# Merging the local attention heads and the quantised feed-forward into one software-pipelined stage

## The diff under test

One block for both sublayers.

The local heads and the feed-forward now stand in one block with one list of steps. The feed-forward of a sequence starts 23 steps after that sequence's first pair of heads, and one hidden tile is done in each of 6 of its 8 steps, for 256 tokens instead of 512. The turning of the normalised x is done per sequence inside the steps, and the weights are converted at step 20. PSUM is shared out anew: the transposed scores have two banks in place of four, the context one in place of two, and each exponential is split in two. Silu is made of a hyperbolic tangent, with 0.5 and the scales folded into the next product, which gives VectorE one operation more per tile; the low part of the hidden tile goes from VectorE to GpSimd. The scales are loaded ahead of the codes. In the mixture, the sums of the last SUMS sequences are loaded into the place of the tile ring, and no longer wait for an earlier sequence.

```diff
+
+        def second_sum(b):
+
+            if b >= NSEQ - SUMS:
+                return extra[:, b % SUMS, :], extra_in[b % SUMS], 32
+            return second[:, b % SUMS, :], sums_in[b % SUMS], 32 * (b // SUMS + 1)
...
-                if b >= SUMS:
+                if SUMS <= b < NSEQ - SUMS:
                     sp.wait_ge(res.x_final, res.final(b - SUMS))
                 rows = slice((b - PARTS[q][0]) * T, (b - PARTS[q][0] + 1) * T)
-                for k, dst in enumerate((m.branch[:, pair(b)], second[:, b % SUMS, :])):
+                other, arrived, _ = second_sum(b)
+                for k, dst in enumerate((m.branch[:, pair(b)], other)):
                     sp.dma_start(dst.rearrange("p (u d) -> p u d", u=2),
-                                 m.io["sums"][q][k][rows, :].rearrange("(u p) d -> p u d", p=P)).then_inc(sums_in[b % SUMS], 16)
+                                 m.io["sums"][q][k][rows, :].rearrange("(u p) d -> p u d", p=P)).then_inc(arrived, 16)
...
-    LST, LPV, LCOPY, LBACK, LNORM, LSUM = 11, 12, 13, 14, 15, 16
+    LST, LPV, LCOPY, LBACK, LNORM, LSUM = 11, 12, 13, 13, 14, 15
+    FIRST = PAIRS + LSUM
+    HXN, HTURN, HUP, HHID, HDOWN, HOUT, HADD = 0, 1, 2, 3, 5, 11, 12
+    UP = KT * HIDT * P
+    CODES = 2 * UP + HIDT * D
+    HALFWAY = CODES // 2
+    CONVERT = PAIRS + LST + 1
...
-        s_ps = [ctx.enter_context(nc.psum_tensor(f"ws_ps{k}", [P, 2, T], F32)) for k in range(2)]
-        st_ps = [ctx.enter_context(nc.psum_tensor(f"wst_ps{k}", [P, 2, 2, T], F32)) for k in range(2)]
-        o_ps = [ctx.enter_context(nc.psum_tensor(f"wo_ps{k}", [P, 2, T], F32)) for k in range(2)]
+        codes = sb("codes", [P, CODES], I32)
+        wts = sb("qweights", [P, CODES], F32R)
+        scales = sb("qscales", [P, 2 * HIDT])
...
+        s_ps = [bank(f"ws_ps{k}") for k in range(2)]
+        st_ps = [bank(f"wst_ps{k}") for k in range(2)]
+        o_ps = bank("wo_ps")
+        up_ps = [bank(f"qu_ps{k}") for k in range(2)]
+        down_ps = bank("qo_ps")
...
+        def feed(s, lag):
+
+            n, left = divmod(s - FIRST - lag, PAIRS)
+            return n if left == 0 and 0 <= n < NSEQ else None
+
+        def hidden(s, lag):
+
+            n, k = divmod(s - FIRST - lag, PAIRS)
+            return (n, k, n * HIDT + k) if k < HIDT and 0 <= n < NSEQ else None
+
+        ALL = range(STEPS + FIRST - PAIRS + HADD + 1)
...
+            sp.dma_start(scales[:, :], m.io["scales"]).then_inc(small, 16)
+            sp.dma_start(s_down[:, :], m.io["s_down"]).then_inc(small, 16)
             load(2)
+            sp.dma_start(codes[:, :], m.io["codes"]).then_inc(codes_in, 16)
             for n in range(NSEQ):
...
+                if n >= 5:
+                    store(n - 5)
+            for n in range(NSEQ - 5, NSEQ):
+                store(n)
+            sp.wait_ge(stored, 16 * NSEQ)
...
+                if (n := feed(s, HOUT)) is not None:
+                    z.factors(pool, 0, n, 0)
+                if (n := feed(s, HADD)) is not None:
+                    z.add(pool, n, 0)
+                if job := hidden(s, HHID):
+                    n, k, g = job
+                    pool.wait_ge(h_high, g + 1)
+                    wait(pool, down_done, g - 1)
+                    pool.tensor_tensor(h[:, g % 2, 1, :], hid[:, g % 2, :], h[:, g % 2, 0, :].bitcast(F32), ALU.subtract).then_inc(h_low, 1)
...
             def turned_scores(n, j, u, k):
-                g, r, rows = n * PAIRS + j, n % RING, slice(ODD * u, ODD * u + STACK + 1)
-                mm = pe.matmul(st_ps[g % 2][:, u, k, :], ks[r][rows, j, k * P:(k + 1) * P], qs[r][rows, j, :],
+                r, rows = n % RING, slice(ODD * u, ODD * u + STACK + 1)
+                mm = pe.matmul(st_ps[u][:, k, :], ks[r][rows, j, k * P:(k + 1) * P], qs[r][rows, j, :],
                                start=True, stop=True)
-                if u == 0 and k == 1:
-                    mm.then_inc(st_done, 1)
+                if k == 1:
+                    mm.then_inc(st_done[u], 1)
+
+            def up(n, k, g):
+                if k == 0:
+                    if n == 0:
+                        pe.wait_ge(low_codes, 1)
+                        pe.wait_ge(high_codes, 1)
+                    pe.wait_ge(xt_low, n + 1)
+                wait(pe, hid_ready, g - 1)
+                for o, base in ((0, 0), (1, UP)):
+                    for kt in range(KT):
+                        for part in range(2):
+                            mm = pe.matmul(up_ps[g % 2][:, o, :], wts[:, base + (kt * HIDT + k) * P:base + (kt * HIDT + k + 1) * P],
+                                           xt[:, n % 2, part, kt, :], start=kt == 0 and part == 0, stop=kt == KT - 1 and part == 1)
+                mm.then_inc(up_done, 1)
+
+            def down(n, k, g):
+                if k == 0:
+                    wait(pe, down_out, n)
+                pe.wait_ge(h_low, g + 1)
+                for t in range(2):
+                    for part in range(2):
+                        mm = pe.matmul(down_ps[:, t, :], h[:, g % 2, part, t * P:(t + 1) * P],
+                                       wts[:, 2 * UP + k * D:2 * UP + (k + 1) * D], start=k == 0 and part == 0 and t == 0,
+                                       stop=k == HIDT - 1 and part == 1, skip_group_check=True)
+                mm.then_inc(down_done, 1)
...
                     for t in range(2):
                         if p:
                             scores(p[0], 2 * p[1] + u, t)
                         if q:
                             turned_scores(*q, 1 - u, t)
+                    if u == 0 and (job := hidden(s, HUP)):
+                        up(*job)
                 if (i := group(s, LPV)) is not None:
                     n, quarter = divmod(i, 4)
-                    pe.wait_ge(exp_ready, 2 * i + 2)
-                    wait(pe, o_out, i - 1)
+                    pe.wait_ge(exp_ready, 4 * i + 4)
+                    wait(pe, o_out, i)
...
+                if job := hidden(s, HDOWN):
+                    down(*job)
...
-                        mm = pe.transpose(o_ps[i % 2][:, 1, t * P:(t + 1) * P], context[:, i % 2, t * P:(t + 1) * P], m.ident[:, :])
+                        mm = pe.transpose(o_ps[:, 1, t * P:(t + 1) * P], context[:, i % 2, t * P:(t + 1) * P], m.ident[:, :])
                     mm.then_inc(back_done, 1)
+                if (n := feed(s, HTURN)) is not None:
+                    pe.wait_ge(xn_ready, n + 1)
+                    wait(pe, hid_ready, n * HIDT)
+                    for u in range(2):
+                        for kt in range(KT):
+                            mm = pe.transpose(up_ps[1][:, kt, u * P:(u + 1) * P], xn[:, n % 2, u * D + kt * P:u * D + (kt + 1) * P], m.ident[:, :])
+                    mm.then_inc(turned, 1)
 
         @block.scalar
         def _(act):
             for s in ALL:
+                if s == CONVERT:
+                    act.wait_ge(scales_ready, 1)
+                    act.wait_ge(codes_in, 16)
+                    act.activation(wts[:, HALFWAY:], codes[:, HALFWAY:], ACT.Copy, bias=-ZERO).then_inc(high_codes, 1)
                 if (n := last(s, 1)) is not None:
                     act.wait_ge(top_turned, n + 1)
...
-                if q := at(s, LST):
-                    g = q[0] * PAIRS + q[1]
-                    act.wait_ge(st_done, g + 1)
-                    wait(act, pv_done, g // 2 - 1)
-                    act.activation(probs[:, g % 4].rearrange("p u k t -> p (u k t)"), st_ps[g % 2].rearrange("p u k t -> p (u k t)"),
-                                   ACT.Exp, scale=SCALE).then_inc(exp_ready, 1)
                 if (i := group(s, LCOPY)) is not None:
                     act.wait_ge(pv_done, i + 1)
                     wait(act, back_done, i - 1)
-                    act.copy(context[:, i % 2, :], o_ps[i % 2][:, 0, :]).then_inc(context_ready, 1)
+                    act.copy(context[:, i % 2, :], o_ps[:, 0, :]).then_inc(context_ready, 1)
+                if q := at(s, LST):
+                    g = q[0] * PAIRS + q[1]
+                    wait(act, pv_done, g // 2 - 1)
+                    for u in (1, 0):
+                        act.wait_ge(st_done[u], g + 1)
+                        act.activation(probs[:, g % 4, u].rearrange("p k t -> p (k t)"), st_ps[u][:, :, :].rearrange("p k t -> p (k t)"),
+                                       ACT.Exp, scale=SCALE).then_inc(exp_ready, 1)
+                if job := hidden(s, HHID):
+                    n, k, g = job
+                    act.wait_ge(hid_ready, g + 1)
+                    wait(act, down_done, g - 1)
+                    act.copy(h[:, g % 2, 0, :], hid[:, g % 2, :]).then_inc(h_high, 1)
+                if job := hidden(s, HUP):
+                    n, k, g = job
+                    act.wait_ge(up_done, g + 1)
+                    wait(act, hid_ready, g - 1)
+                    act.activation(gated[:, g % 2, :], up_ps[g % 2][:, 0, :], ACT.Tanh, scale=half[:, k:k + 1]).then_inc(gated_ready, 1)
```

(121 more changed lines are left out.)

148 lines of the change are left out of this document (4 added, 144 removed).

## The program it belongs to

```python
x = x + _layernorm(_L0_attn_ref(_layernorm(x), ...))
x = x + _layernorm(_L0_ffn_ref(_layernorm(x), ...))     # its last sums: moved by the change
x = x + _layernorm(_L1_attn_ref(_layernorm(x), ...))    # 16 heads of width 16
x = x + _layernorm(_L1_ffn_ref(_layernorm(x), ...))

# _L1_attn_ref: local attention in windows of 256 keys for each block of 128 queries; the 62 queries
# with the largest norm, the first and the last attend to all keys
scores = jnp.where(valid, jnp.einsum('nhbqd,nhbkd->nhbqk', qb, kb) / math.sqrt(d), NEG)
ctx = jnp.einsum('nhbqk,nhbkd->nhbqd', jax.nn.softmax(scores), vb)

# _L1_ffn_ref: hidden width 704, padded by the kernel to 6 tiles of 128
W = (wq.astype(jnp.float32) - 128.0) * scale[:, None]
gate = jax.nn.silu(_qlinear(x, wq_gate, s_gate))
up = _qlinear(x, wq_up, s_up)
return _qlinear(gate * up, wq_down, s_down)
```

## Baseline

| what | value |
|---|---|
| median of 3 runs | 1260.23 us |
| the profiled execution: its own time, its span | 1260.83 us, 1259.5 us |
| PE busy | 979.0 us (78%) |
| DVE busy | 917.3 us (73%) |
| ACT busy | 699.5 us (56%) |
| POOL busy | 637.0 us (51%) |
| mean granted TensorE clock | 0.861 of full speed |

### Profiler output for the unedited kernel

How to read it: one execution, slowest core, us unless ns; L and a number is a source line. 1 busy time by engine, 2 the same in 40 slices (tenths; PEclk the granted TensorE clock), 3 DMA queues, 4 the chain that set the end, 5 groups by cost and what they waited for, 6 DMA issues and landing times. The chain is left out here.

```text
span 1259.5 us, 23539 instructions
## 1 busy us (share of the span) xinstructions
PE 979.0 (78%) x6698; PEld 839.1 (67%) x6698; DVE 917.3 (73%) x2691; ACT 699.5 (56%) x1813; POOL 637.0 (51%) x596
## 2 busy tenths in 40 slices
PE   2389999999999976663878998890692888775894
PEld 1279999999999975562767887780482544443774
DVE  4789999999999966877656777873463566754465
ACT  5357677776777745462656765661520344555453
POOL 5567777777777744386687666664200011111032
PEclk9779999999999996775999998995795566886897
DMA  6097000000000009123566775563264131302001
GB/s 225 0 284 212 1 0 0 0 0 0 0 0 0 0 13 344 40 103 120 126 128 116 113 142 102 107 95 88 100 227 111 43 93 53 94 12 77 4 26 42
DMA packets 83369, 102.00 MB, mean 81 GB/s; under 512 B 9925, under 2 KB 73176, under 8 KB 82904
## 3 DMA queue, kind: packets, MB, share of 16 engines
q1 hardware_dynamic: 66680, 80.00, 20.7%
q0 software_dynamic: 16608, 21.01, 10.1%
HBM read 51.47 MB, written 49.22 MB: 80 GB/s over the span
## 5 line engine op out<-in xcount | busy, mean ns | idle before, releaser
L1134 POOL DMA_INDIRECT sums<-y,token_ids x94 | 146.3, 1556 | 69.3 <-ACT y L1211 44.2
L740 POOL TENSOR_TENSOR probs<-probs,inv 128x256 f32<-128x256 f32 (+1 forms) x128 | 125.9, 1002 | 100.3 <-DVE inv L768 100.3
L1429 PE MATMUL up_ps<-up_high_w,xt 128*128 (+1 forms) x440 | 142.5, 367 | 20.3 <-issue 10.2
L819 DVE TENSOR_TENSOR qpart<-qb,trig 64x512 f32<-64x512 f32 x128 | 135.9, 1062 | 7.7 <-ACT qb L686 4.9
L291 POOL TENSOR_TENSOR r_rstd<-r_ve,minus_half 128x2 f32<-128x2 f32 x24 | 17.1, 712 | 229.5 <-DVE r_ve L279 229.5
L724 ACT ACTIVATE probs<-probs,neg 128x128 f32<-128x128 f32 (+1 forms) x256 | 114.0, 460 | 2.3 <-DVE neg L789 2.3
L1844 PE MATMUL ws_ps<-k_stack,q_stack 50*128 50x256 f32 x256 | 73.1, 413 | 52.0 <-DVE wtop L1936 26.9
L1429 PEld LDWEIGHTS up_ps<-up_high_w,xt 128*128 128x128 f32 x440 | 86.1, 203 | 37.9 <-issue 36.5
L1936 DVE TENSOR_REDUCE wtop<-ws_ps 128x2 f32<-128x512 f32 x128 | 82.9, 688 | 33.1 <-PE ws_ps L1844 32.6
L1844 PEld LDWEIGHTS ws_ps<-k_stack,q_stack 50*128 50x128 f32 x256 | 51.1, 258 | 74.9 <-DVE wtop L1936 41.1
L1917 ACT ACTIVATE wprobs<-wst_ps 128x1024 f32<-128x1024 f32 x64 | 65.4, 1024 | 61.8 <-PE wst_ps L1869 61.7
(11 more groups left out here) (246 smaller groups left out, 3482.4 us busy)
## 6 DMA issues: line engine op xcount, KB each, us to landing
sorted<-blank SPq DMA_DIRECT2D x2, 6227.5 KB, 26.5
shared_space<-sorted SPq DMA_DIRECT2D x94, 132.5 KB
qk_scratch<-wqk SPq DMA_DIRECT2D x16, 512.0 KB, 3.3
q_stack<-qk_scratch SPq DMA_DIRECT2D x96, 64.0 KB
k_stack<-qk_scratch SPq DMA_DIRECT2D x96, 64.0 KB
up_raw<-in_up SPq DMA_DIRECT2D x8, 704.0 KB, 9.6
sums<-blank SPq DMA_DIRECT2D x2, 1152.0 KB, 27.4
codes<-in_codes SPq DMA_DIRECT2D x1, 2304.0 KB, 8.4
```

The lines of the kernel that those rows point to most:

```text
L740: ins = pool.tensor_tensor(probs[:, j % 4, :, cols], probs[:, j % 4, :, cols], inv[:, j % 4, t:4:2].rearrange("p (u o) -> p u o", o=1).to_ ...
L819: ins = dve.tensor_tensor(qpart[a:a + 64, :].rearrange("p (u t) -> p u t", u=2), qb[z:z + 64, r, :].rearrange("p (u t) -> p u t", u=2), w[ ...
L1134: pool.indirect_dma_start(m.io["sums"][q][j % 2], bass.IndirectOffsetOnAxis(ids[:, tile_number(i) % 8:tile_number(i) % 8 + 1], 0), y[:, i ...
L1429: mm = pe.matmul(out, xt[:, r, part, kt * P:(kt + 1) * P], weights(of, kt), start=kt == 0 and (part, of) == (0, 0), stop=last and kt == KT ...
```

## Expected

With neither TensorE nor VectorE full in the heads, feed-forward fills their gaps, dependences setting 3.5 us a shared step: from 965 us, 4 less, plus 57, 2, 144, 47 and 12, gives 1223 us, between 1198 and 1250.

## Measured

Change in run time: -0.86%.

The kernel with the merged stage takes 1248.91 us (median of 20 runs, 1240.38 to 1260.58), and the kernel before 1259.18 us in the same rounds: a ratio of 0.9914, with a 95% interval of 0.9894 to 0.9933. It is faster by 0.9%, about 10 us, where 37 us were forecast. The profiled execution took 1249.81 us, with a span of 1248.5 us.

A forecast was written before the change was run, and what follows sets the result against it.

The forecast's parts named there:

- the drain: After the shared steps: 18 hidden tiles left at 2.0 us with three turnings of 3.5 us between, 47 us, then the tail.
- What the kernel spends before the merged stage: Before the first scores at 965 us: 4 us earlier, because the last sums no longer wait on x.
- The heads before the feed-forward joins, with the conversion: Start of the merged stage: 23 steps of heads alone at 2.5 us, 57 us, plus 2 us for the conversion inside.
- A shared step: Heads and one hidden tile together: 3.5 us expected with the dependences; 41 such steps, 144 us.
- The feared coupling by fewer PSUM banks: In shared steps: single banks for context and transposed scores couple the pipelines; part of the slower case, 4.7 us a step.
- The tail: End of the kernel, after the last hidden tiles: 12 us.
- The strongest way to end slower: In shared steps: in-order queues couple, clock near 0.7, 4.7 us a step, 49 us added, about 1272 us; slower: chance 0.06.
- ScalarE stays below the other two engines in a shared step: In shared steps: ScalarE is less busy than both TensorE and VectorE.
- VectorE's share: In a shared step: 1.7 us busy, plus about 1.0 us for two more products and the turning.

## Review

### Why the prediction had the direction right and the size wrong

The measured gain is 10 us of 1259, where 37 were forecast. The main cause is the drain, the time after the last plain scores (the heads' first pass, from which the maxima are taken), in which the feed-forward of the last three sequences (18 of 48 hidden tiles) has little left to share steps with. It takes 85 us from the start of the last plain score, some 82 from the end of that step, and the forecast had 59 from there: 23 us are missing. The other terms held within a few us.

- **What the kernel spends before the merged stage (forecast 4 us less): wrong by 3 us.** The last sums of the mixture no longer wait for a buffer, but their stretch fell only from 24.4 to 23.3 us. The first plain score came at 967.1 us instead of 965.2 in one profiled execution, and at 962.8 in another of the same kernel.
- **The heads before the feed-forward joins, with the conversion (forecast 59 us): right,** 58.9 us from the first score to the first turning.
- **A shared step (forecast 3.5 us): right in size, in part by luck.** The 40 steps from the first to the sixth turning took 143.1 us, 3.6 each: the first eight 4.2 each at a granted clock of 0.70, the others 3.4 at 0.99 to 1.00. The forecast added TensorE's 2.0 us of heads, read at a clock of 0.74, to 1.7 us a tile read at full clock, and didn't foresee that the clock would rise. TensorE is busy 24 us in 27.5. With half the gate and up matmuls left out, a sequence at full clock took 25.6 us while TensorE's work fell by 2.7, so TensorE sets most, not all, of the step. The feared coupling by fewer PSUM banks isn't there: the heads alone in the new layout took 155.2 us between first and last score, and 156.6 before.
- **The drain: the step that failed.** It was priced as 18 hidden tiles at 2.0 us, three turnings (the transposing of a sequence's normalised x) at 3.5 and a tail of 12. That is 15.5 us a sequence. The tail was right (11.8 us from the last matmul). The three sequences took 25.0, 24.3 and 18.3 us, and some 2 us passed before the first of them. Two things were missing from the price.
  1. The slow form of the feed-forward itself, with its residual steps. Each sequence also needs moments, factors, a norm and a sum for two sublayers, in the same in-order lists as the tiles. The feed-forward with all heads left out took 20.9 us a sequence, and 17.1 when these steps were left out as well. So the residual steps are 3.8 of the 5.4 us by which a sequence exceeds 15.5, and 1.6 are the tiles and the turning (why those take longer than 2.0 and 3.5 us stays open). In the drain without leftover heads the three sequences took 20.3, 21.1 and 18.3 us, 13 us more than priced.
  2. The heads don't end with their last plain score. Transposed scores, exponentials and products with the values follow for 11 to 13 steps more. With them TensorE is busy 23.2 us of the 25.0 of the drain's first sequence, and without them 12.0 of 20.3. With them left out the drain fell from 84.9 to 76.2 us, by 8.7, and the kernel's ratio to the kernel before from 0.9931 (0.9893 to 0.997) to 0.9817 (0.974 to 0.9895).

  Together that is about 22 us of the 23 that are missing. Each of these stretches is from one profiled execution.
- **The strongest way to end slower (in-order queues couple the two pipelines, the clock stays near 0.7, a shared step takes 4.7 us): only the clock was seen, and briefly.** The first shared sequence of the profiled execution ran at 0.70, at 4.2 us a step. The other four ran at 0.99 to 1.00.

Seen as a whole: the kernel before does the feed-forward in 79 us, 9.9 us for each 256 tokens, with matmuls of 512 columns and TensorE busy 72 us of it, at a granted clock of 0.95:

```profile
1168.50:1247.50 79.00, 71.85 (x384) 60.50 (x384) 45.47 (x90) 36.12 (x61) 14.54 (x18) 0.95 0.06 20
```

The merged form, which goes sequence by sequence, takes 20.9 us for the same tokens when it stands alone, with TensorE busy 13.4 us at a clock of 0.83. Beside the heads that is well hidden: 27.5 us for both, where the heads alone take 19.7 (155.2 us for 63 steps, times eight). In the drain it is not, and there three sequences in the slow form use up nearly all that was saved by removing the transition and the separate block. The merge brings 9.6 us in the shared part and 3 us behind it.

The forecast also said that ScalarE stays below the other two engines in a shared step, and that holds: it is busy 18 us in 27.5, TensorE 24 and VectorE 22. VectorE's share was forecast as 1.7 + 1.0 us a step and measured 2.7. The Trainium skill says in "ScalarE: Activation LUTs", section "Table sets: the hidden batching unit", that exponential and tangent stand in one set, so that going from one to the other loads no table. The trace agrees: one load of 1.28 us at 981.51 in the whole merged stage, where the kernel before had a second one at 1172.4 for Silu.

### What to carry to other kernels

Before two stages are merged in a pipeline, price the form that the second stage takes when it runs alone in the pipeline's order (20.9 us a sequence here, against 9.9 in its own block), because the drain is paid at about that price, times the number of items still open when the first stage runs out (18.3 to 21.1 us each here, without the leftovers). Count in the drain all that still lags behind the first stage's last step, and the small residual steps that share in-order queues with the large ones. A run with work left out can come at a lower granted clock and end no faster, so compare stretches at the same granted clock before the totals, and run the unchanged kernel beside every such run, on the same chip.

### What the chip showed that was not expected

TensorE's clock has two levels, 1.2 and 2.4 GHz, and the feed-forward's work beside the heads raised it. The heads alone in the merged layout ran at a mean granted clock of 0.70, with TensorE busy 143 us of 195; with the feed-forward beside them the shared steps ran at 0.99 to 1.00 from 1060 to 1194 us, with TensorE busy 118 of 134. The eight steps of a sequence took 27.5 us at 1.00, 30.3 at 0.87 and 33.5 at 0.70. The Trainium skill says in "TensorE: Matmul & The Clock Gate", Part 1, that the clock is throttled by default and activity releases it. The traces agree in direction for these two stretches.

Less work did not mean less time. With four of eight gate and up matmuls left out, the drain's first sequence took 34.5 us at a clock of 0.54, and with the leftover heads cut to 8 queries 32.2 us at 0.52, where the merged kernel with all its work took 25.0 us at 1.00. With the low part of the hidden tile moved to VectorE, and all of TensorE's work left in, it took 34.0 us at 0.68, so a low clock there isn't tied to work left out. Each is one profiled execution, and with the leftovers left out wholly the clock was 0.91 there. Which executions fall and which don't was not settled.
